# Low-rank projections of a gated-residual and recurrent kernel: two passes on a stationary block of high and low columns side by side, in place of three passes on two blocks

## The chip, the cores and the metric

One Trainium2 chip, one core. The metric is the device time of one execution in microseconds (us); lower is better. Five engines work side by side: TensorE (PE), VectorE (DVE), ScalarE (ACT), GpSimd (POOL) and SyncE (SP, which here only issues DMAs). Each runs its own instructions in program order, and they wait for each other by semaphores.

## The reference

Inputs are x (16 x 512 x 512, batch, time, features) and a conditioning vector for each of the 16 batch rows. With R = 8 and every product in float32:

```python
w = gelu(layernorm(cond) @ W1 + bias1) @ W2 + bias2      # 16 x 16384
a1, b1, a2, b2 = [t.reshape(B, D, R) for t in split(w, 4)]
u   = einsum('btd,bdr->btr', x, a2)                      # rank 8, other factors for every batch row
mid = gelu(x @ base_down + einsum('btr,blr->btl', u, b2))
v   = einsum('blr,btl->btr', b1, mid)
out = mid @ base_up.T + einsum('bkr,btr->btk', a1, v)
x1  = 2 * x + out
h_t = tanh(x1[:, t] @ Wx + b + h_(t-1) @ Wh)             # 512 steps, h_(-1) = cond
y   = x1 + h
```

## The kernel before

**Two streams on one TensorE.** The 512 time steps form 16 chunks of 32 (TC = 32). For each step the recurrence needs `h @ Wh`: 32 small matmuls (`quadrant`, L839, 128x32, float16 parts), then VectorE's `tensor_reduce` into `z` (L634, two halves), ScalarE's `tanh` (L450, two halves), and VectorE's split of h into a high and a low float16 part (L639 and L642, for each half), after which the next step's 32 matmuls may start. This chain is serial over all 512 steps. Everything else of the reference (the "bulk" of the next chunk: transposes of x, u, mid, v, out, x1 @ Wx) is cut into pieces and put into the 32 slots of the chunk before, so that TensorE does a piece of bulk between the recurrence matmuls of one step and those of the next. The function `chunk(c, par, ...)` exists once per engine; its loop over `t` is the slot number, and all order is written out by hand by tables: `XT_SLOT`, `Y_SLOT`, `U_SLOT = (2, 3, 3, 4)`, `V_SLOT = (14, 14, 15, 15)`, and `MID_SLOTS`, `OUT_SLOTS`, `XW_SLOTS` (slots from 4, 16 and 25 on). Chunk -1 (bulk of chunk 0, no recurrence) runs first and chunk 15 has recurrence alone. So chunks 0 to 14, fifteen of them, hold both streams.

**Precision.** A product in full precision is made from three float32r passes on high and low parts, `PASSES = ((HI, HI), (HI, LO), (LO, HI))`, activation part first, weight part second.

**Low-rank products.** `rank_in(out_bank, fac_s, src, k)` (L802 to L810) computes u (from `a2_s` and `act_s`) and v (from `b1_s` and `mid_s`). The 16 batch rows are two groups of 8; 8 rows x rank 8 = 64 columns of factors, which `factor` writes twice side by side (REPS = 2), so a stationary block has 128 columns: 64 and the same 64 again. For every k tile there are 2 groups x 3 passes = 6 matmuls of 256 columns (L807). The result holds all batch rows' factors against every row's activations; a mask keeps the block diagonal.

**VectorE after u and v** (L688 to L705, once in slot 4 for u and once in slot 15 for v): in the last slot of the matmuls it waits for them (`u_mm` or `v_mm`), reads one column (`seen`, L693), and takes the masked values out of PSUM into `rank` (`copy_predicated`, L694); in the slot after that it rounds (`rank_hi`, L697) and makes `rank_s` with `scalar_tensor_tensor` (L703): partitions 0 to 63 of `rank_s` get the high part (written as float32r, `negsel` is 0 there) and partitions 64 to 127 the low part (`rank` less `rank_hi`, `negsel` is -1 there). In program order the L694 of a slot stands ahead of the next step's L634, and L697 and L703 ahead of the L634 after that.

**Other names used below.** L790 and L778 are the preparation of the factors from W2 (the first 180 us), L574 VectorE's low part of a W2 tile, L610 and L611 the split of a factor tile. In chunk -1 ScalarE makes `wx_s` high (L470, slot 6), GpSimd then makes its low part (L381). `WH_MAX` (slot 17) is VectorE's maximum over Wh (L662 to L664), for which TensorE waits at L907. L821 are the matmuls that add the low-rank part from `rank_s` into mid and out; they wait for `rank_done`. L649, L711 and L715 are VectorE's 128x512 operations for x low, x whole and mid low. L437 places the next step's x part into PSUM on ScalarE. L429 and L462 are plain ScalarE copies from PSUM.

Of the kernel before, what the change touches and what calls it, by code (L numbers as in the profile page):

```python
# [5 lines left out]
P = 128  # L6
# [3 lines left out]
U32 = mybir.dt.uint32  # L10
# [77 lines left out]
def build(nc: bass.Bass, x, cond, down, up, gamma, beta, w1, bias1, w2, bias2, wx, wh, b, y):  # L88
# [15 lines left out]
    with ExitStack() as ctx:  # L104
# [14 lines left out]

        a2_s = sb("a2_s", [P, 2, KT, GROUPS, P], F32R)  # L120
        b1_s = sb("b1_s", [P, 2, KT, GROUPS, P], F32R)

# [13 lines left out]
        gel = sb("gel", [P, 2, COLS])  # L136
        rank = sb("rank", [P, COLS])
        rank_hi = sb("rank_hi", [P, COLS], F32R)
        rank_s = sb("rank_s", [P, COLS], F32R)
        mask = sb("mask", [P, COLS], U32)  # L140
        mask_b = sb("mask_b", [P, 2, GB])
        mask_i = sb("mask_i", [P, GB], U32)
        negsel = sb("negsel", [P, 1])
        ident = sb("ident", [P, P])
        z = sb("z", [P, KT, B])
        hf = sb("hf", [P, 4, KT, B])
        hs = sb("hs", [P, KT, PARTS, B], F16)
        seen = sb("seen", [P, 1])
        h0s = sb("h0s", [P, KT, PARTS, B])
# [83 lines left out]
        xhi_done = sem("xhi_done")  # L233
        xlo_done = sem("xlo_done")
        rank_sel = sem("rank_sel")
        rank_rnd = sem("rank_rnd")
# [162 lines left out]
        def _(act):  # L399
# [41 lines left out]
            def chunk(c, par, recur=True, bulk_on=True, y_on=True):  # L441
                nxt, np_ = c + 1, 1 - par if recur else par
                for t in range(TC):
# [27 lines left out]
                    if not recur and t == WH_HI:  # L471
                        act.wait_ge(scl_done, 1)
                        nc.scalar.activation(wh_s[:, 0], stage[:, 1], ACT.Identity, scale=w_scale).then_inc(wh_hi, 1)
                    for m in tile_at(MID_AT, t):
                        act.wait_ge(mid_mm, nxt * KT + m + 1)
                        need(act, mid_done, nxt * KT + m - 1)
                        if m == 0:
                            need(act, out_mm, nxt * KT)
                        nc.scalar.activation(gel[:, m % 2], bulk[:, BANK_MID[m], :], ACT.Gelu)
                        nc.scalar.activation(mid_s[:, HI, m], bulk[:, BANK_MID[m], :],  # L480
                                             ACT.Gelu).then_inc(gel_done, 1)
# [32 lines left out]
        def _(dve):  # L514
# [40 lines left out]

            nc.vector.memset(negsel[0:P // 2, :], 0.0)
            nc.vector.memset(negsel[P // 2:P, :], -1.0)
            nc.vector.memset(rank[:], 0.0)
# [4 lines left out]
            for g in range(GROUPS):  # L563
                last = nc.vector.tensor_copy(mv[:, g], mask_i[:].rearrange("p (b o) -> p b o", o=1)
                                             .broadcast_to([P, GB, TC]))
            link(last)
# [32 lines left out]
            def split_factor(n):  # L599

                q, dt = W2_TILES[n]
                if q in (1, 2):
                    dst = (b1_s if q == 1 else a2_s)[:, :, dt].rearrange("p s g n -> p s (g n)")
                    src = fac[:, n % 2].rearrange("p g e b r -> p (g e b r)")
                    dve.wait_ge(fac_done, n + 1)
                else:
                    dst = (a1_s if q == 0 else b2_s)[:, :, :, dt * P:(dt + 1) * P]
                    src = turned(n).rearrange("p (g n) -> p g n", g=GROUPS)
                    dve.wait_ge(fac_tr, (n % 8) - 3 if n < 8 else (n - 12) + 5)
# [17 lines left out]
            def chunk(c, par, recur=True, bulk_on=True, y_on=True):  # L627
                nxt, np_ = c + 1, 1 - par if recur else par
                for t in range(TC):
# [58 lines left out]
                    for e, last_slot, mm, bank in ((0, U_SLOT[-1], u_mm, BANK_U), (1, V_SLOT[-1], v_mm, BANK_V)):  # L688

                        if t == last_slot:  # L690
                            dve.wait_ge(mm, nxt + 1)

                            nc.vector.tensor_copy(seen[:], bulk[:, bank, 0:1])  # L693
                            nc.vector.copy_predicated(rank[:], mask[:], bulk[:, bank, :]).then_inc(rank_sel, 1)  # L694
                        if t == last_slot + 1:
                            dve.wait_ge(rank_sel, 2 * nxt + e + 1)
                            nc.vector.tensor_copy(rank_hi[:], rank[:]).then_inc(rank_rnd, 1)  # L697
                            dve.wait_ge(rank_rnd, 2 * nxt + e + 1)
                            if e == 0:
                                need(dve, out_mm, nxt * KT)  # L700
                            else:
                                dve.wait_ge(mid_mm, (nxt + 1) * KT)
                            nc.vector.scalar_tensor_tensor(out=rank_s[:], in0=rank_hi[:].bitcast(F32),  # L703
                                                           scalar=negsel[:, 0:1], in1=rank[:], op0=ALU.mult,
                                                           op1=ALU.add).then_inc(rank_done, 1)  # L705
                    for k in tile_at(XALL_AT, t):
# [25 lines left out]
        def _(pe):  # L732
# [69 lines left out]
            def rank_in(out_bank, fac_s, src, k):  # L802


                for g in range(GROUPS):
                    for p, (a, w) in enumerate(PASSES):
                        last = nc.tensor.matmul(bulk[:, out_bank, g * GC:(g + 1) * GC], fac_s[:, w, k, g, :],  # L807
                                                src[:, a, k, g * GC:(g + 1) * GC], start=(k == g == p == 0),
                                                stop=(k == KT - 1 and p == len(PASSES) - 1), skip_group_check=True)
                return last  # L810
# [158 lines left out]
```

## Time and profile before

| | us |
|---|---|
| median of 3 runs (1451.06 to 1454.4) | 1451.15 |
| the profiled execution's own time | 1452.22 |
| its span in the trace | 1450.4 |
| TensorE busy, share of the span | 1410.9, 97% |
| TensorE weight loads | 1165.9, 80% |
| VectorE busy | 1018.5, 70% |
| ScalarE busy | 712.3, 49% |
| GpSimd busy | 205.3, 14% |
| mean granted TensorE clock, share of 2.4 GHz | 0.962 |

The time outside the span is the launch. Shares of busy time are sums over the whole execution; a matmul's end is modelled, so matmuls in a row overlap in the record and a busy TensorE is not one at its peak. In the timeline, rows of one engine that follow each other are merged (x12 is twelve instructions), the first number is the start and the second how long the merged row lasts, and the square brackets hold the idle time of the engine ahead of the row and what ended it.

### The profile page before, as it was taken

What the parts mean: (1) busy time and instruction counts of PE and PEld (TensorE: products, weight loads), DVE (VectorE), ACT (ScalarE), POOL (GpSimd) and SP (SyncE); (2) the same over time, 40 slices, a digit from 0 to 9 for tenths busy, and PEclk for the clock granted to TensorE, in tenths of its full rate; (3) what the DMA queues carried; (4) which work ended last, traced back from release to release, by engine and by line L of the source; (5) the groups of instructions that cost most, each with busy time, mean ns of one, the idle gap of its engine ahead of it and who ended that gap; (6) DMA issues with size and microseconds to landing.
All of it is one profiled execution on the core that took longest, in us unless ns stands there. A gap on an engine that the chain in (4) does not pass through costs nothing.

```text
span 1450.4 us, 50764 instructions
## 1 busy us (share of the span) xinstructions
PE 1410.9 (97%) x21164; PEld 1165.9 (80%) x21164; DVE 1018.5 (70%) x3698; ACT 712.3 (49%) x2526; POOL 205.3 (14%) x525
## 2 busy tenths in 40 slices
PE   6999999999999999999999999999999999999995
PEld 4566688888888888888888888888888888888864
DVE  5856465767676768686777777776767676767663
ACT  4544324454545455454545454545454545454542
POOL 0100010111111111111111111111111111111111
PEclk9766689999999999999999999999999999999998
DMA  8666500001010101010101010101010000100000
GB/s 314 213 210 204 164 29 31 2 24 39 16 47 7 56 2 61 2 61 2 61 2 60 3 61 2 58 6 49 14 41 22 31 31 24 39 9 25 5 30 30
DMA packets 38836, 75.69 MB, mean 52 GB/s; under 512 B 3249, under 2 KB 3265, under 8 KB 38609
## 3 DMA queue, kind: packets, MB, share of 16 engines
q1 hardware_dynamic: 38608, 72.46, 14.8%
q8 instruction: 167, 2.74, 0.8%
q14 instruction: 61, 0.49, 0.1%
HBM read 55.68 MB, written 16.78 MB: 50 GB/s over the span
## 4 chain that ended last, share of the span: by engine, by line
PE 93%; DVE 3%; ACT 2%; issue 1%; DMA 0%; SPq 0%; ACTq 0%; POOLq 0%; POOL 0%; DVEq 0%
PE bulk L818 38%; PE rec L839 28%; PE bulk L807 7%; PE bulk L790 5%; PE bulk L821 4%; PE rec L778 4%; PE bulk L868 2%; PE bulk L884 2%; ACT hf L450 1%; DVE z L634 1%; ACT rec L437 1%; PE bulk L747 0%; DVE mid_s L574 0%; DVE act_s L574 0%; DMA work<-in_L_cond_W_dram 0%
## 5 line engine op out<-in xcount | busy, mean ns | idle before, releaser
L839 PEld LDWEIGHTS rec<-hs,wh_s 128*128 128x128 f16 x16352 | 449.6, 96 | 121.4 <-DVE hs L642 64.8
L450 ACT ACTIVATE hf<-z,scl 128x32 f32<-128x32 f32 x1024 | 273.6, 315 | 541.0 <-DVE z L634 536.9
L839 PE MATMUL rec<-hs,wh_s 128*128 128x32 f16 x16352 | 500.3, 177 | 8.4 <-ACT rec L437 4.0
L634 DVE TENSOR_REDUCE z<-rec 128x32 f32<-128x96 f32 x1024 | 229.6, 256 | 171.2 <-PE rec L839 149.2
L393 POOL TENSOR_TENSOR work<-work,hf 128x64 f32<-128x64 f32 x512 | 194.5, 380 | 1044.2 <-ACT hf L450 1044.2
L639 DVE TENSOR_SCALAR hs<-hf 128x32 f16<-128x32 f32 x1024 | 268.5, 262 | 103.1 <-ACT hf L450 103.0
L642 DVE SCALAR_TENSOR_TENSOR hs<-hf,hs 128x32 f16<-128x32 f32 x1024 | 197.7, 193 | 35.3
L818 PE MATMUL bulk<-act_s,down_s 128*128 128x512 f32 x768 | 217.9, 407 | 0.0
L818 PE MATMUL bulk<-mid_s,up_s 128*128 128x512 f32 x768 | 215.7, 407 | 0.0
L818 PE MATMUL bulk<-act_s,wx_s 128*128 128x512 f32 x768 | 203.4, 404 | 0.0
L437 ACT ACTIVATE rec<-work 128x32 f32<-128x32 f32 x1008 | 182.2, 211 | 0.0
L818 PEld LDWEIGHTS bulk<-act_s,wx_s 128*128 128x128 f32 x768 | 136.0, 188 | 24.2
L818 PEld LDWEIGHTS bulk<-mid_s,up_s 128*128 128x128 f32 x768 | 132.8, 188 | 19.0
L818 PEld LDWEIGHTS bulk<-act_s,down_s 128*128 128x128 f32 x768 | 131.7, 188 | 17.7
L778 PEld LDWEIGHTS rec<-fold,work 32*128 32x128 f32 x256 | 62.0, 329 | 6.9 <-issue 6.9
L409 ACT CAST act_s<-work 128x2048 fp32r<-128x2048 f32 x16 | 30.4, 1898 | 69.0 <-issue 34.0
L778 PE MATMUL rec<-fold,work 32*128 32x16 f32 x256 | 63.6, 388 | 0.0
L790 PE MATMUL bulk<-act_s,h_s 128*32 128x512 f32 x128 | 56.0, 610 | 5.0 <-issue 3.9
L807 PE MATMUL bulk<-act_s,a_s 128*128 128x256 f32 x384 | 57.3, 293 | 0.0
L649 DVE TENSOR_TENSOR act_s<-bulk,act_s 128x512 fp32r<-128x512 f32 x64 | 43.9, 687 | 14.8 <-ACT act_s L459 14.8
L807 PE MATMUL bulk<-mid_s,b_s 128*128 128x256 f32 x384 | 53.3, 289 | 0.0
L489 ACT ACTIVATE work<-bulk,bs,scl 128x512 f32<-128x512 f32 x48 | 37.0, 774 | 29.8 <-PE bulk L818 29.8
(121 smaller groups left out, 1196.4 us busy)
## 6 DMA issues: line engine op xcount, KB each, us to landing
work<-in_L_cond_W_dram SPq DMA_DIRECT2D x33, 1024.0 KB, 5.7
work<-in_x_dram SPq DMA_DIRECT2D x64, 256.0 KB
out_dram<-work SPq DMA_DIRECT2D x64, 256.0 KB
stage<-in_L_cond_base_up_dram SPq DMA_DIRECT2D x1, 1024.0 KB, 14.7
stage<-in_L_cond_base_down_dram SPq DMA_DIRECT2D x1, 1024.0 KB, 8.7
stage<-in_L_cond_Wx_dram SPq DMA_DIRECT2D x1, 1024.0 KB, 12.8
stage<-in_L_cond_Wh_dram SPq DMA_DIRECT2D x1, 1024.0 KB, 14.9
bias2T<-in_L_cond_bias_dram SPq DMA_DIRECT2D x4, 16.0 KB, 2.1
```

The lines of the kernel that those rows point to most:

```text
L393: nc.gpsimd.tensor_tensor(xs, xs, hf[:, t % 4], ALU.add).then_inc(sum_done, 1)
L437: nc.scalar.activation(R[f][:, :, PARTS, :], xw[:, par].rearrange("p k (b t) -> p k b t", t=TC)[:, f * HT:(f + 1) * HT, :, t], ACT.Copy).t ...
L450: nc.scalar.activation(hf[:, t % 4, half], z[:, half], ACT.Tanh, scale=inv).then_inc(tanh_done, 1)
L634: nc.vector.tensor_reduce(z[:, f * HT:(f + 1) * HT], R[f].rearrange("p m j b -> p m b j"), AX.X, ALU.add).then_inc(z_done, 1)
L639: nc.vector.tensor_scalar(hs[:, half, 0, :], hf[:, t % 4, half], H_SCALE, None, ALU.mult).then_inc(hi_done, 1)
L642: nc.vector.scalar_tensor_tensor(out=hs[:, half, 1, :], in0=hf[:, t % 4, half], scalar=H_SCALE, in1=hs[:, half, 0, :], op0=ALU.mult, op1=A ...
L778: last = nc.tensor.matmul(rec[:, n % 2, r * B:(r + 1) * B], wv[:, :, r], fold[:], start=True, stop=True)
L790: last = nc.tensor.matmul(bulk[0:2 * B, 2 + n % 2, :], h_s[:, k].rearrange("p s b -> p (s b)"), w2_s[n % 2][:, part, k, :], start=(part == ...
L807: last = nc.tensor.matmul(bulk[:, out_bank, g * GC:(g + 1) * GC], fac_s[:, w, k, g, :], src[:, a, k, g * GC:(g + 1) * GC], start=(k == g = ...
L818: mm = nc.tensor.matmul(bulk[:, banks[m], :], w_s[:, w, k, m * P:(m + 1) * P], src[:, a, k, :], start=(i in starts), stop=(i in ends), ski ...
L821: mm = nc.tensor.matmul(bulk[:, banks[m], k * GC:(k + 1) * GC], rank_f[:, -1 - p, k, m * P:(m + 1) * P], rank_s[:, k * GC:(k + 1) * GC], s ...
L839: last = nc.tensor.matmul(R[fo][:, m, 0:PARTS, :], wh_s[:, q, k, n * P:(n + 1) * P], hs[:, k, :, :], start=(m == k == q == 0), stop=(k == ...
```

## The change

`a2_s` and `b1_s` lose their axis of high and low parts. The 128 columns of one stationary block are now the 64 high columns and the 64 low columns side by side, and `rank_in` makes two passes on it, with the activation's high part and its low part, 4 matmuls per k tile in place of 6. Partitions 0 to 63 of the result hold the sum with the high factors, 64 to 127 that with the low ones, and the two halves must be added: ScalarE copies partitions 64 to 127 from PSUM into `both` (64 partitions), VectorE adds partitions 0 to 63 to it, selects by the mask into `rank` (now 64 partitions, both operands in SBUF), and in the next slot writes the high part to partitions 0 to 63 of `rank_s` and the low part to 64 to 127. `seen`, `negsel` and `rank_hi` go. Two semaphores come, `rank_low` (ScalarE to VectorE) and `rank_sum` (VectorE's add to its select).

```diff
-        a2_s = sb("a2_s", [P, 2, KT, GROUPS, P], F32R)
-        b1_s = sb("b1_s", [P, 2, KT, GROUPS, P], F32R)
+        a2_s = sb("a2_s", [P, KT, GROUPS, P], F32R)
+        b1_s = sb("b1_s", [P, KT, GROUPS, P], F32R)
...
@@ ScalarE, chunk: behind place and the copies of y, ahead of the gelu of mid
+                    for e, last_slot, mm, bank in ((0, U_SLOT[-1], u_mm, BANK_U), (1, V_SLOT[-1], v_mm, BANK_V)):
+                        if t == last_slot:
+                            act.wait_ge(mm, nxt + 1)
+                            need(act, rank_sel, 2 * nxt + e)
+                            nc.scalar.copy(both[:], bulk[P // 2:P, bank, :]).then_inc(rank_low, 1)
...
@@ VectorE, split_factor
-                    dst = (b1_s if q == 1 else a2_s)[:, :, dt].rearrange("p s g n -> p s (g n)")
-                    src = fac[:, n % 2].rearrange("p g e b r -> p (g e b r)")
+                    dst = (b1_s if q == 1 else a2_s)[:, dt].rearrange("p g (s n) -> p s g n", s=2)
+                    src = fac[:, n % 2, :, 0].rearrange("p g b r -> p g (b r)")
...
@@ VectorE, chunk
                         if t == last_slot:
-                            dve.wait_ge(mm, nxt + 1)
-                            nc.vector.tensor_copy(seen[:], bulk[:, bank, 0:1])
-                            nc.vector.copy_predicated(rank[:], mask[:], bulk[:, bank, :]).then_inc(rank_sel, 1)
+                            dve.wait_ge(rank_low, 2 * nxt + e + 1)
+                            nc.vector.tensor_tensor(both[:], both[:], bulk[0:P // 2, bank, :],
+                                                    ALU.add).then_inc(rank_sum, 1)
+                            dve.wait_ge(rank_sum, 2 * nxt + e + 1)
+                            nc.vector.copy_predicated(rank[:], mask[:], both[:]).then_inc(rank_sel, 1)
                         if t == last_slot + 1:
                             dve.wait_ge(rank_sel, 2 * nxt + e + 1)
-                            nc.vector.tensor_copy(rank_hi[:], rank[:]).then_inc(rank_rnd, 1)
-                            dve.wait_ge(rank_rnd, 2 * nxt + e + 1)
                             if e == 0:
                                 need(dve, out_mm, nxt * KT)
                             else:
                                 dve.wait_ge(mid_mm, (nxt + 1) * KT)
-                            nc.vector.scalar_tensor_tensor(out=rank_s[:], in0=rank_hi[:].bitcast(F32),
-                                                           scalar=negsel[:, 0:1], in1=rank[:], op0=ALU.mult,
-                                                           op1=ALU.add).then_inc(rank_done, 1)
+                            nc.vector.tensor_copy(rank_s[0:P // 2, :], rank[:]).then_inc(rank_rnd, 1)
+                            dve.wait_ge(rank_rnd, 2 * nxt + e + 1)
+                            nc.vector.tensor_tensor(rank_s[P // 2:P, :], rank[:], rank_s[0:P // 2, :].bitcast(F32),
+                                                    ALU.subtract).then_inc(rank_done, 1)
...
@@ TensorE, rank_in
-                    for p, (a, w) in enumerate(PASSES):
-                        last = nc.tensor.matmul(bulk[:, out_bank, g * GC:(g + 1) * GC], fac_s[:, w, k, g, :],
-                                                src[:, a, k, g * GC:(g + 1) * GC], start=(k == g == p == 0),
-                                                stop=(k == KT - 1 and p == len(PASSES) - 1), skip_group_check=True)
+                    for a in (HI, LO):
+                        last = nc.tensor.matmul(bulk[:, out_bank, g * GC:(g + 1) * GC], fac_s[:, k, g, :],
+                                                src[:, a, k, g * GC:(g + 1) * GC], start=(k == g == a == 0),
+                                                stop=(k == KT - 1 and a == LO), skip_group_check=True)
```

The order on VectorE around u (slots 4 and 5) of a chunk with both streams, before; line numbers are those of the kernel before:

```order
L639 TENSOR_SCALAR hs<-hf 128x2x16
L642 SCALAR_TENSOR_TENSOR hs<-hf,hs 128x2x16
L693 COPY seen<-bulk 128x1
L694 COPY_PREDICATED rank<-mask,bulk 128x512
L634 TENSOR_REDUCE z<-rec 128x32 x2
L639 TENSOR_SCALAR hs<-hf 128x2x16
L642 SCALAR_TENSOR_TENSOR hs<-hf,hs 128x2x16
L639 TENSOR_SCALAR hs<-hf 128x2x16
L642 SCALAR_TENSOR_TENSOR hs<-hf,hs 128x2x16
L697 CAST rank_hi<-rank 128x512
L703 SCALAR_TENSOR_TENSOR rank_s<-rank_hi,negsel,rank 128x512
L634 TENSOR_REDUCE z<-rec 128x32 x2
```

The same place in the changed kernel, whose line numbers are 3 higher from the recurrence on:

```order
L642 TENSOR_SCALAR hs<-hf 128x2x16
L645 SCALAR_TENSOR_TENSOR hs<-hf,hs 128x2x16
L695 TENSOR_TENSOR both<-both,bulk 64x512
L698 COPY_PREDICATED rank<-mask,both 64x512
L637 TENSOR_REDUCE z<-rec 128x32 x2
L642 TENSOR_SCALAR hs<-hf 128x2x16
L645 SCALAR_TENSOR_TENSOR hs<-hf,hs 128x2x16
L642 TENSOR_SCALAR hs<-hf 128x2x16
L645 SCALAR_TENSOR_TENSOR hs<-hf,hs 128x2x16
L705 CAST rank_s<-rank 64x512
L707 TENSOR_TENSOR rank_s<-rank,rank_s 64x512
L637 TENSOR_REDUCE z<-rec 128x32 x2
```

Two long operations now stand ahead of the first `z` where one long and one tiny one stood; around v (slots 15 and 16) it is the same. On ScalarE the place is chunk -1, from the last copies of the W2 preparation to the first gelu of mid, before:

```order
L429 COPY work<-bulk 32x512 x3
L459 CAST act_s<-bulk 128x512 x4
L470 CAST wx_s<-stage 128x2048
L479 ACTIVATE gel<-bulk 128x512
L480 ACTIVATE mid_s<-bulk 128x512
```

and in the changed kernel:

```order
L429 COPY work<-bulk 32x512 x3
L459 CAST act_s<-bulk 128x512 x4
L478 COPY both<-bulk 64x512
L470 CAST wx_s<-stage 128x2048
L484 ACTIVATE gel<-bulk 128x512
L485 ACTIVATE mid_s<-bulk 128x512
```

The copy of u's lower half, which waits for `u_mm`, stands ahead of the cast of `wx_s`, whose end releases GpSimd's L381.

## Rows read from the trace of the kernel before

**Rows 1.** The page's chain that ended last, by line.

```profile
PE bulk L818 38%; PE rec L839 28%; PE bulk L807 7%; PE bulk L790 5%; PE bulk L821 4%; PE rec L778 4%; PE bulk L868 2%; PE bulk L884 2%; ACT hf L450 1%; DVE z L634 1%; ACT rec L437 1%; PE bulk L747 0%; DVE mid_s L574 0%; DVE act_s L574 0%; DMA work<-in_L_cond_W_dram 0%
```

**Rows 2.** Timeline, chunk 15, one step: start us, us, engine, line, instructions, idle before.

```profile
1391.34 0.46 DVE L634 TENSOR_REDUCE z<-rec 128x32 f32<-128x96 f32 x2 [0.46 <-PE rec L839]
...
1392.45 0.94 PEld L839 LDWEIGHTS rec<-hs,wh_s 128*128 128x128 f16 x32 [0.59 <-DVE hs L642]
...
1393.33 0.46 DVE L634 TENSOR_REDUCE z<-rec 128x32 f32<-128x96 f32 x2 [0.46 <-PE rec L839]
```

**Rows 3.** Timeline, chunk 5: z ahead of slots 3 and 4, recurrence matmuls behind slot 6.

```profile
621.97 0.46 DVE L634 TENSOR_REDUCE z<-rec 128x32 f32<-128x96 f32 x2 [0.18 <-PE rec L839]
...
624.30 0.46 DVE L634 TENSOR_REDUCE z<-rec 128x32 f32<-128x96 f32 x2 [0.19 <-PE rec L839]
...
630.40 0.86 PEld L839 LDWEIGHTS rec<-hs,wh_s 128*128 128x128 f16 x32 [0.28 <-DVE hs L642]
```

**Rows 4.** Timeline, chunk 5, slots 14 to 17 (around v).

```profile
647.05 0.46 DVE L634 TENSOR_REDUCE z<-rec 128x32 f32<-128x96 f32 x2 [0.75 <-PE rec L839]
...
649.37 1.50 PEld L807 LDWEIGHTS bulk<-mid_s,b_s 128*128 128x128 f32 x12
649.38 0.46 DVE L634 TENSOR_REDUCE z<-rec 128x32 f32<-128x96 f32 x2
...
650.12 0.36 ACT L437 ACTIVATE rec<-work 128x32 f32<-128x32 f32 x2
...
650.91 0.87 PEld L839 LDWEIGHTS rec<-hs,wh_s 128*128 128x128 f16 x32
...
651.11 0.16 DVE L693 COPY seen<-bulk 128x1 f32<-128x1 f32 x1 [0.17 <-PE bulk L807]
651.18 0.73 DVE L694 COPY_PREDICATED rank<-mask,bulk 128x512 f32<-128x512 uint32 x1
...
651.81 0.40 DVE L634 TENSOR_REDUCE z<-rec 128x32 f32<-128x96 f32 x2
...
653.26 0.42 DVE L697 CAST rank_hi<-rank 128x512 fp32r<-128x512 f32 x1
653.71 0.75 DVE L703 SCALAR_TENSOR_TENSOR rank_s<-rank_hi,negsel,rank 128x512 fp32r<-128x512 f32 x1
...
654.38 0.42 DVE L634 TENSOR_REDUCE z<-rec 128x32 f32<-128x96 f32 x2
...
655.50 0.95 PEld L839 LDWEIGHTS rec<-hs,wh_s 128*128 128x128 f16 x32 [0.28 <-DVE hs L642]
```

**Rows 5.** Lines L429 and L649: count, ns shortest/median/longest, first and last start, form.

```profile
L429 ACT COPY work<-bulk x32: 565/570/575, 25.2 to 177.1; 32x512 f32<-32x512 f32 x32
L649 DVE TENSOR_TENSOR act_s<-bulk,act_s x64: 680/685/693, 182.7 to 1303.5; 128x512 fp32r<-128x512 f32 x64
```

**Rows 6.** Timeline, VectorE at the start: a write to partitions 64 to 127, and the next.

```profile
9.16 0.06 DVE L557 MEMSET negsel<- 64x1 f32 x1
9.37 0.48 DVE L558 MEMSET rank<- 128x512 f32 x1 [0.15 <-issue]
```

**Rows 7.** Timeline, chunk -1: ScalarE, GpSimd, VectorE and TensorE.

```profile
189.19 1.91 ACT L470 CAST wx_s<-stage 128x2048 fp32r<-128x2048 f32 x1
191.18 4.60 POOL L381 TENSOR_TENSOR wx_s<-stage,wx_s 128x2048 fp32r<-128x2048 f32 x1 [134.60 <-ACT wx_s L470]
192.22 0.16 DVE L693 COPY seen<-bulk 128x1 f32<-128x1 f32 x1 [0.89 <-PE bulk L807]
193.94 2.13 DVE L697 CAST rank_hi<-rank 128x512 fp32r<-128x512 f32 x1
196.91 0.74 PE L821 MATMUL bulk<-rank_s,b_s 128*128 128x256 f32 x4 [0.38 <-DVE rank_s L703]
215.68 0.27 PE L907 MATMUL rec<-ident,wmax 128*1 128x128 f32 x1 [1.12 <-DVE wmax L664]
```

**Rows 8.** Windows at the end: us, busy by engine, granted clock, DMA share, GB/s.

```profile
1436.00:1439.00 3.00, 0.55 (x6) 0.31 (x3) 0.00 (x0) 1.41 (x3) 0.00 (x0) 0.96 0.15 16
```

More of the change, by code:

```diff
@@ L136, in build @@
         gel = sb("gel", [P, 2, COLS])
-        rank = sb("rank", [P, COLS])
-        rank_hi = sb("rank_hi", [P, COLS], F32R)
+        both = sb("both", [P // 2, COLS])
+        rank = sb("rank", [P // 2, COLS])
         rank_s = sb("rank_s", [P, COLS], F32R)
-        mask = sb("mask", [P, COLS], U32)
+        mask = sb("mask", [P // 2, COLS], U32)
         mask_b = sb("mask_b", [P, 2, GB])
         mask_i = sb("mask_i", [P, GB], U32)
-        negsel = sb("negsel", [P, 1])
         ident = sb("ident", [P, P])
@@ L147, in build @@
         hs = sb("hs", [P, KT, PARTS, B], F16)
-        seen = sb("seen", [P, 1])
         h0s = sb("h0s", [P, KT, PARTS, B])
@@ L234, in build @@
         xlo_done = sem("xlo_done")
+        rank_low = sem("rank_low")
+        rank_sum = sem("rank_sum")
         rank_sel = sem("rank_sel")
@@ L553, in _ @@
             nc.vector.tensor_copy(h0s[:, :, 0, :], h0)
-            nc.vector.memset(negsel[0:P // 2, :], 0.0)
-            nc.vector.memset(negsel[P // 2:P, :], -1.0)
             nc.vector.memset(rank[:], 0.0)
@@ L563, in _ @@
             for g in range(GROUPS):
-                last = nc.vector.tensor_copy(mv[:, g], mask_i[:].rearrange("p (b o) -> p b o", o=1)
-                                             .broadcast_to([P, GB, TC]))
+                last = nc.vector.tensor_copy(mv[:, g], mask_i[0:P // 2, :].rearrange("p (b o) -> p b o", o=1)
+                                             .broadcast_to([P // 2, GB, TC]))
             link(last)
```

## The prediction

> **What bounds the kernel now.** I read the page's chain first: 77% of it is the matmuls of L818, L839, L807 and L821 [rows 1], with L807, the line that the change shortens, at 7%. That is an average, so the next view is the step. In chunk 15, which has almost no bulk, a step takes 2.00 us from one z to the next, 1.11 from z to the next recurrence matmuls and 0.88 from these to z [rows 2]. This is the floor of the serial chain. In chunks 0 to 14 the timeline shows longer steps: 2.33 in slot 3 [rows 3], 2.33 in slot 14 [rows 4], with TensorE full. So a slot can lose matmul time only down to the floor. And VectorE runs in order: whatever stands ahead of z in its program can delay the step, whatever TensorE does. In slot 15 z came 0.90 after the recurrence matmuls began, right behind the select L694, and in slot 16 the step took 2.57, because L697 and L703 stand ahead of z [rows 4]. So the places to cost are slots 2 to 6 for u and 14 to 17 for v, step by step.
>
> **What TensorE saves.** Twelve L807 matmuls fill from 649.37 to the recurrence matmuls at 650.91, 0.128 each [rows 4]. A third goes: 0.26 in slot 2 (two of six), 0.51 in slots 3, 14 and 15 (four of twelve), 0.26 in slot 4. That is 2.05 per chunk, 31 us over the fifteen, if none of it met a floor.
>
> **What VectorE gets.** Before, z of the next step followed 0.63 behind the start of L694 [rows 4]. Now ScalarE's copy must end, then an add, then the select.
> - The copy, 64x512 from PSUM: the nearest row is 32x512 from PSUM, 0.570 [rows 5]; taken as 0.58.
> - The add has the form of L649 (one operand in PSUM), 0.685 [rows 5]. Its partitions are half, but time goes by columns: the 32-partition copy still takes over 1 ns a column. Between two operations that wait for each other lie 0.03, as between L697 and L703 [rows 4].
> - The select with its operands in SBUF is not in the trace. Above, 0.73 as L694 from PSUM; below, 0.42 as the cast L697, which has one input and both sides in SBUF [rows 4]. It has two inputs as L649 has, so I take 0.69, and the next operation starts 0.60 after it.
> - In the slot after: cast 0.42 as now, and a subtraction, 0.69 (L649) for 0.75 (L703).
> - That subtraction writes to partitions 64 to 127. The one place where the trace shows such a write with an operation behind it has that operation start 0.15 after the write's end [rows 6], while z starts 0.08 ahead of the end of L703 (653.71 + 0.75 against 654.38) [rows 4]. I take 0.04 behind the end, between the two, so z comes 2.64 behind the z before, where it was 2.57.
>
> The Trainium skill, page "VectorE: DVE Perf Modes", section "Two Vector instructions with no wait between them", says that an instruction whose operand starts in another group of 32 partitions than the last one's is held until all earlier ones have finished. By it the overlap is lost, and the row at 9.37 [rows 6] agrees; without it my sum below would be about 3.5 us less.
>
> **u, in the times of chunk 5.** Slot 2 gives 0.26. Slot 3 is cut by VectorE's L649 at its end to about 2.06, so it gives 0.27, and z of slot 4 moves from 624.30 [rows 3] to 623.77. ScalarE is free 1.02 behind z (650.12 + 0.36 against 649.38, less 0.08 of overlap) [rows 4], and the four matmuls of slot 4 are done by then. Copy to 1.60, add from 1.64 to 2.33, select from 2.36, next z at 2.97: 626.74. Then 2.64: 629.38. The recurrence matmuls behind slot 6 start 1.11 later, 630.49, where they started at 630.40 [rows 3]; TensorE alone would be ready one full slot, 2.30 (650.91 to 655.50 over two [rows 4]), behind the matmuls of 626.74 + 1.11, at 630.15. So u, with five slots of shortened or equal matmul work, comes out at **+0.09**: the whole saving of slots 2 to 4 is eaten. In chunk 0 slot 2 is not TensorE's (no y yet), once +0.3.
>
> **v.** Slot 14 falls to the chain: recurrence matmuls at 647.05 + 1.18, z at 649.11 to 649.18 for 649.38. TensorE's last v matmul was seen by VectorE at 651.11, 0.20 behind the next matmuls' start [rows 4]; with 0.35 less in slot 14 (648.23 for 650.91 - 2.33), 0.51 less in slot 15 and 0.08 for the slower recurrence group it is seen at about 650.32. Copy to 650.91, add 650.95 to 651.64, select from 651.67, z at 652.27 for 651.81. Then 2.63 (ending as above): 654.90 for 654.38. Recurrence matmuls at 656.02 for 655.50 [rows 4]: **+0.52**. TensorE would have been ready at 655.7. Behind this its slots are full, and a delay stays.
>
> Sum of the fifteen chunks: 15 x 0.61 + 0.3 = **+9.5**.
>
> **Chunk -1.** ScalarE's new copy waits for u and stands ahead of L470. L470 started at 189.19 and took 1.91; GpSimd's L381 followed at 191.18 and took 4.60; the cast L697, 0.42 elsewhere, took 2.13 and ended 0.29 behind the end of L381; TensorE then waited for the pair, to 196.91 [rows 7]. VectorE saw the end of u at 192.22 [rows 7]. Now u, a third of 24 matmuls shorter, ends 1.1 sooner, the copy runs from 191.15 to 191.73, L470 ends at 193.56, L381 runs from 193.64 to 198.24. The cast is due at 193.90, behind L381's start, so it ends at 198.5, the subtraction at 199.26, and TensorE resumes at 199.3, 2.4 late. The maximum over Wh follows v on VectorE and TensorE already waited 1.12 for it [rows 7], so the matmuls saved in v give nothing either; the longer chain there makes it 2.6. The Trainium skill, "SBUF — State Buffer", section "Who interferes with whom", says that a cast in the two-port mode and GpSimd lock each other out for a whole instruction. If the cast were not locked out it would be done by 194.4 and this term would be near 0.2, not 2.6; the 2.13 us row is its trace. TensorE idles about 3.9 us there. At the end of the execution the granted clock fell from 2.4 to 1.2 GHz 0.24 before 1439, some 2.2 us after the last matmul (0.96 over 3 us) [rows 8]. A fall here costs half of what is then done at 1.2 GHz: I add 1.0, within 0 and 2.5. **+3.6**.
>
> **Costed at nothing.** The halved factor splits (L610, L611) lie in the preparation beside a full TensorE. The memsets that go lie ahead of a wait for data. The added ScalarE copy ends before the next tanh is due, in a gap of 1.3 us (from 650.48 to the z at 651.81 [rows 4]); that the tanh waits for z, not for ScalarE, is its cover, and the copy's own length is in the chain above.
>
> **Sum:** 9.5 + 3.6 = +13.1 us. Against the profiled execution, 1452.22, that is 1465.3; that execution was 1.1 above the median of the runs, 1451.15, from which I forecast **1464**. A measurement of this kernel can tell about 0.3%, 4.4 us, from no change.
>
> **Rivals.**
> - *TensorE's saving pays.* It decides from the point where z of slot 5 comes by 2.30 behind that of slot 4 (TensorE ready at 623.77 + 1.11 + 2.30 = 627.18, less 1.11), where I have 2.97. If operations on 64 partitions took half (copy 0.29, add and select 0.34, cast 0.21), u would give 0.9 and v 0.6, about 23 us less, with the term of chunk -1 some 1430. For it: the matmuls are 77% of the chain. Against: a 32-partition copy still takes 0.570 [rows 5]. Smaller savings of this kind, to 1446, belong here too. 0.10.
> - *The select is fast,* 0.42: 0.27 less at either place, u -0.18, v +0.25, 1.1 over fifteen chunks, with 0.3 and 3.6 about 1456. 0.14.
> - *Nothing is held behind the write to partitions 64 to 127:* z 0.12 earlier, 0.06 to 0.10 per place carried through, u about 0 and v +0.39: 1460 to 1461. The same time comes if the cast in chunk -1 gets ahead of L381. 0.22.
> - *The forecast,* 1462 to 1466: 0.42. *Worse,* a select of 0.75, a hold of 0.15, a later copy and the clock's 2.5: 1466 to 1470. 0.12.
> - *The preparation shifts.* There too GpSimd runs an L381, beside VectorE's L574, which has two operands in SBUF; with the shorter L610 and L611 ahead of it, L574 starts some 0.2 sooner and may get ahead of it. What that gives back lies between 0 and one such operation, 4.60 [rows 7]; I take 2 at most for what TensorE sees. This only widens the low end.
>
> So faster by over 0.3% 0.10, within 0.3% (to 1455.5) 0.13, slower 0.77. The range of eight in ten takes in the fast select with some of the preparation's gain below and most of the worse case above: 1454 to 1469.
>
> **What would show it.** L807 should have 512 rows in place of 768. The step of slot 4 should take about 2.97 and that of slot 5 2.64, those of slots 15 and 16 3.1 and 2.63; slots 3 and 14 should fall to 2.05 to 2.15. From slot 7 to 13 and from slot 18 on steps should be as before, and a whole chunk about 0.6 longer. In chunk -1 the cast should take over 4 us. The prediction is wrong if the new select takes under 0.5, if z follows the add and select closer than 0.6, or if GpSimd's L381 starts behind the cast.

## The result, and the profile after

The changed kernel takes 1468.9 us (median of 4 runs, 1463.47 to 1471.55) against 1451.11 us; the ratio is 1.0112, with a 95% interval of 1.008 to 1.0144. It is slower, within the range that was forecast but at its upper end, and above the 1462 to 1466 that the prediction held most likely. The profiled execution is the fastest of the four, 1463.47 us with a span of 1461.8. Why the others lie 5 to 8 us above it is a question of its own, answered in part below.

The page's first part and chain, to be read against the table of before and [rows 1]; the first line is the chain by engine before, the rest is after:

```profile
PE 93%; DVE 3%; ACT 2%; issue 1%; DMA 0%; SPq 0%; ACTq 0%; POOLq 0%; POOL 0%; DVEq 0%
...
PE 1401.4 (96%) x20908; PEld 1142.9 (78%) x20908; DVE 1028.2 (70%) x3696; ACT 730.4 (50%) x2558; POOL 206.2 (14%) x525
...
PE 72%; DVE 14%; ACT 10%; issue 2%; DMA 0%; SPq 0%; ACTq 0%; POOLq 0%; POOL 0%; DVEq 0%
PE bulk L821 31%; PE rec L842 22%; PE bulk L793 6%; ACT hf L450 5%; PE bulk L824 4%; PE rec L781 4%; PE bulk L810 2%; DVE z L637 2%; DVE act_s L652 2%; DVE hs L642 2%; ACT rec L437 2%; DVE rank L698 2%; DVE both L695 2%; DVE rank_s L707 2%; ACT both L478 1%
```

TensorE has 256 matmuls fewer and its share of the chain fell from 93% to 72%; the chain now runs through VectorE's and ScalarE's operations of each step, among them the four new ones (L478, L695, L698, L707).

u in chunk 5, slots 4 and 5 and the z that ends slot 5, timeline (line numbers are now 3 higher):

```profile
628.40 0.41 DVE L637 TENSOR_REDUCE z<-rec 128x32 f32<-128x96 f32 x2
629.13 0.36 ACT L437 ACTIVATE rec<-work 128x32 f32<-128x32 f32 x2
629.51 0.58 ACT L478 COPY both<-bulk 64x512 f32<-64x512 f32 x1
629.81 0.97 PE L842 MATMUL rec<-hs,wh_s 128*128 128x32 f16 x32
630.13 0.68 DVE L695 TENSOR_TENSOR both<-both,bulk 64x512 f32<-64x512 f32 x1 [0.18 <-ACT both L478]
630.62 1.64 PE L821 MATMUL bulk<-act_s,down_s 128*128 128x512 f32 x6
630.84 0.74 DVE L698 COPY_PREDICATED rank<-mask,both 64x512 f32<-64x512 uint32 x1
631.48 0.40 DVE L637 TENSOR_REDUCE z<-rec 128x32 f32<-128x96 f32 x2
632.57 1.05 PE L842 MATMUL rec<-hs,wh_s 128*128 128x32 f16 x32 [0.31 <-ACT rec L437]
632.92 0.41 DVE L705 CAST rank_s<-rank 64x512 fp32r<-64x512 f32 x1
633.37 0.69 DVE L707 TENSOR_TENSOR rank_s<-rank,rank_s 64x512 fp32r<-64x512 f32 x1
634.09 0.42 DVE L637 TENSOR_REDUCE z<-rec 128x32 f32<-128x96 f32 x2
```

The recurrence matmuls of the next step had begun at 629.81. In [rows 2] z follows them by 0.88, which would be 630.7 here, but z came at 631.48, behind add and select. TensorE ended its bulk matmuls at 632.26 and stood idle for 0.31 us until 632.57. Around v, chunk 5, slots 14 to 16, the places of [rows 4]:

```profile
651.88 0.46 DVE L637 TENSOR_REDUCE z<-rec 128x32 f32<-128x96 f32 x2 [0.74 <-PE rec L842]
654.02 0.41 DVE L637 TENSOR_REDUCE z<-rec 128x32 f32<-128x96 f32 x2
655.20 0.58 ACT L478 COPY both<-bulk 64x512 f32<-64x512 f32 x1
655.82 0.68 DVE L695 TENSOR_TENSOR both<-both,bulk 64x512 f32<-64x512 f32 x1 [0.27 <-ACT both L478]
656.53 0.76 DVE L698 COPY_PREDICATED rank<-mask,both 64x512 f32<-64x512 uint32 x1
657.18 0.40 DVE L637 TENSOR_REDUCE z<-rec 128x32 f32<-128x96 f32 x2
658.28 1.04 PE L842 MATMUL rec<-hs,wh_s 128*128 128x32 f16 x32 [0.64 <-ACT rec L437]
```

I took the time from one z to the next for all 512 steps from the timelines. Medians over chunks 1 to 13, in us:

| slot | 2 | 3 | 4 | 5 | 6 | 14 | 15 | 16 | 17 | 18 | chunk |
|---|---|---|---|---|---|---|---|---|---|---|---|
| before | 2.44 | 2.33 | 2.31 | 2.59 | 2.06 | 2.34 | 2.43 | 2.57 | 2.00 | 2.40 | 75.56 |
| changed | 2.20 | 2.06 | 3.08 | 2.59 | 2.05 | 2.13 | 3.17 | 2.59 | 2.00 | 2.41 | 76.24 |

All other slots agree within 0.04. From the z that opens chunk 0 to that which opens chunk 15 it is 1133.65 us before (237.26 to 1370.91) and 1144.16 now (238.11 to 1382.27), +10.5.

Chunk -1, the timeline rows that answer to [rows 7], the matmuls of u first:

```profile
184.57 2.46 PE L810 MATMUL bulk<-act_s,a_s 128*128 128x256 f32 x16
187.07 0.58 ACT L478 COPY both<-bulk 64x512 f32<-64x512 f32 x1 [1.96 <-PE bulk L810]
187.56 1.90 ACT L470 CAST wx_s<-stage 128x2048 fp32r<-128x2048 f32 x1
189.54 4.53 POOL L381 TENSOR_TENSOR wx_s<-stage,wx_s 128x2048 fp32r<-128x2048 f32 x1 [131.55 <-ACT wx_s L470]
189.82 4.53 DVE L705 CAST rank_s<-rank 64x512 fp32r<-64x512 f32 x1
195.13 0.93 PE L824 MATMUL bulk<-rank_s,b_s 128*128 128x256 f32 x4 [3.74 <-DVE rank_s L707]
207.63 0.74 PE L810 MATMUL bulk<-mid_s,b_s 128*128 128x256 f32 x4 [0.47 <-DVE mid_s L718]
216.54 0.27 PE L910 MATMUL rec<-ident,wmax 128*1 128x128 f32 x1 [2.42 <-DVE wmax L667]
```

and its windows (us, busy by engine, granted clock, DMA share, GB/s):

```profile
190.00:192.00 2.00, 1.39 (x7) 0.81 (x5) 2.00 (x1) 0.00 (x0) 2.00 (x1) 1.00 0.26 102
192.00:194.00 2.00, 0.00 (x0) 0.00 (x0) 2.00 (x1) 0.00 (x0) 2.00 (x1) 1.00 0.26 102
194.00:196.00 2.00, 0.87 (x5) 0.87 (x6) 1.93 (x4) 0.00 (x0) 0.07 (x1) 0.88 0.26 102
196.00:198.00 2.00, 2.00 (x7) 1.52 (x6) 1.19 (x3) 1.08 (x2) 0.00 (x0) 0.50 0.13 51
198.00:200.00 2.00, 2.00 (x10) 1.78 (x9) 0.51 (x1) 0.68 (x2) 0.00 (x0) 0.77 0.00 0
```

From the first matmul of u to the z that opens chunk 0 it is 48.5 us before (188.75 to 237.26) and 53.5 now (184.57 to 238.11), +5.0. The cast of u's rank values (L705) lasted as long as GpSimd's L381 beside it, 4.53 us, TensorE idled 3.74, its granted clock fell to 1.2 GHz (0.50) behind the pause, and TensorE waited 2.42 instead of 1.12 for the maximum over Wh.

But u starts 4.2 us sooner than before (184.57 for 188.75), which is why the profiled execution is only 11 us slower than the profiled one before. So three terms are to be tested: the loops (+10.5), chunk -1 (+5.0), the preparation (-4.2 here).

### The profile page after: what moved, and what is told of

The parts are those of the page before. It is cut to its first block, busy times and chain, and to the rows that moved or that the text cites. A ratio compares the mean times of both kernels' runs of the same rounds, so it can differ in the third digit from the quotient of the medians.

```text
span 1461.8 us, 50313 instructions
## 1 busy us (share of the span) xinstructions
PE 1401.4 (96%) x20908; PEld 1142.9 (78%) x20908; DVE 1028.2 (70%) x3696; ACT 730.4 (50%) x2558; POOL 206.2 (14%) x525
## 4 chain that ended last, share of the span: by engine, by line
PE 72%; DVE 14%; ACT 10%; issue 2%; DMA 0%; SPq 0%; ACTq 0%; POOLq 0%; POOL 0%; DVEq 0%
PE bulk L821 31%; PE rec L842 22%; PE bulk L793 6%; ACT hf L450 5%; PE bulk L824 4%; PE rec L781 4%; PE bulk L810 2%; DVE z L637 2%; DVE act_s L652 2%; DVE hs L642 2%; ACT rec L437 2%; DVE rank L698 2%; DVE both L695 2%; DVE rank_s L707 2%; ACT both L478 1%
## 5 line engine op out<-in xcount | busy, mean ns | idle before, releaser
L842 PEld LDWEIGHTS rec<-hs,wh_s 128*128 128x128 f16 x16352 | 455.8, 96 | 153.2 <-DVE hs L645 104.7
L842 PE MATMUL rec<-hs,wh_s 128*128 128x32 f16 x16352 | 508.1, 177 | 25.2 <-ACT rec L437 19.2
L821 PE MATMUL bulk<-act_s,down_s 128*128 128x512 f32 x768 | 218.1, 407 | 0.0
L821 PE MATMUL bulk<-mid_s,up_s 128*128 128x512 f32 x768 | 215.2, 406 | 0.0
L821 PE MATMUL bulk<-act_s,wx_s 128*128 128x512 f32 x768 | 202.2, 403 | 0.0
L437 ACT ACTIVATE rec<-work 128x32 f32<-128x32 f32 x1008 | 181.6, 210 | 0.2 <-issue 0.2
L821 PEld LDWEIGHTS bulk<-act_s,wx_s 128*128 128x128 f32 x768 | 136.0, 188 | 23.1
L821 PEld LDWEIGHTS bulk<-mid_s,up_s 128*128 128x128 f32 x768 | 132.8, 188 | 18.9
L821 PEld LDWEIGHTS bulk<-act_s,down_s 128*128 128x128 f32 x768 | 132.5, 189 | 17.8
L484 ACT ACTIVATE gel<-bulk 128x512 f32<-128x512 f32 x64 | 38.0, 594 | 28.8 <-PE bulk L824 26.7
L718 DVE TENSOR_TENSOR mid_s<-gel,mid_s 128x512 fp32r<-128x512 f32 x64 | 43.8, 684 | 7.2 <-ACT mid_s L485 7.2
## 6 DMA issues: line engine op xcount, KB each, us to landing
stage<-in_L_cond_Wh_dram SPq DMA_DIRECT2D x1, 1024.0 KB, 15.1
```

The source lines that it names most:

```text
L437: nc.scalar.activation(R[f][:, :, PARTS, :], xw[:, par].rearrange("p k (b t) -> p k b t", t=TC)[:, f * HT:(f + 1) * HT, :, t], ACT.Copy).t ...
L821: mm = nc.tensor.matmul(bulk[:, banks[m], :], w_s[:, w, k, m * P:(m + 1) * P], src[:, a, k, :], start=(i in starts), stop=(i in ends), ski ...
L842: last = nc.tensor.matmul(R[fo][:, m, 0:PARTS, :], wh_s[:, q, k, n * P:(n + 1) * P], hs[:, k, :, :], start=(m == k == q == 0), stop=(k == ...
```

## Experiments

**The changed kernel again.** No edit.

> The changed kernel once more. Theory: its times fall into groups, because in the preparation VectorE's L577 (51.30 us in the profile shown) and GpSimd's L381 (51.45 us) start 0.15 us apart and who starts first holds the shared port. Where L577 starts first the time is near the profiled 1463.5 us; where L381 starts first, L577 takes over 6 us, as it did in the kernel before, and the time is 4 to 8 us longer. If this profile shows a long execution, L577 at about 51 us takes over 6 us in it. Rival: the spread comes from TensorE's clock in chunk -1 alone; then L577 takes 2.3 us in every profile and the granted clock between 194 and 205 us is what differs.

1466.3 us median of six runs (1460.66 to 1469.42); ratio 1.0084 (1.0067 to 1.0101). The profile caught the longest, 1469.42. VectorE's rows from the place where GpSimd came first and held it up (the expectations speak of the port that the two share):

```profile
53.00 4.63 DVE L614 TENSOR_TENSOR a_s<-fac,a_s 128x128 fp32r<-128x128 f32 x1
57.56 2.28 DVE L577 TENSOR_TENSOR act_s<-work,act_s 128x2048 fp32r<-128x2048 f32 x1
```

GpSimd's L381 had started at 52.95, 0.05 us ahead of L614, and here already L614, 0.29 us elsewhere, was held for 4.63. u started at 190.35 instead of 184.57. In the first profile VectorE's L577 was ahead by 0.15 us and it was GpSimd that waited:

```profile
51.30 2.28 DVE L577 TENSOR_TENSOR act_s<-work,act_s 128x2048 fp32r<-128x2048 f32 x1
51.45 6.54 POOL L381 TENSOR_TENSOR down_s<-stage,down_s 128x2048 fp32r<-128x2048 f32 x1 [49.06 <-ACT down_s L433]
```

The theory holds in kind, though the victim was another line than I wrote. In the profile of the kernel before, L381 was first, at 51.88, and L574 started 0.21 us behind it at 52.09 and took 6.63. In the changed kernel either can be first. What that is worth does not follow from these two profiles alone, because their granted clocks between 30 and 80 us differ too (see below). The loops were the same, 76.25 a chunk; chunk -1 took 53.6 us (190.35 to 243.93).

**The kernel before, its first L381 held back.**

```diff
                 pool.wait_ge(w_hi, n + 1)
+                if n == 0:
+                    pool.wait_ge(w2_lo, 9)
```

> The kernel before, with GpSimd's first L381 held until VectorE's ninth low part of W2 is done, so that it never takes the port from it. Theory: L574 at about 52 us takes 2.28 us instead of 6.63, TensorE's waits there go, and chunk -1 starts about 4 us sooner; 1447 us for 1451.1. Rival (the port is no cost to TensorE): no change within 1 us.

1448.53 us, ratio 0.9965 (0.9953 to 0.9977). By the medians the kernel before lost 4.0 us here (1452.49 in the same series). u starts at 182.53 in the profile, which caught the fastest run; the expected 1447 was missed by 1.5, within the scatter of the runs (1446.4 to 1449.1).

**The changed kernel, the same hold.**

> The changed kernel with the same hold on GpSimd. Theory: its times close up to within 1 to 2 us around 1463 us, as every execution now starts chunk -1 early. Against the kernel before with the same hold it is 15 to 16 us slower: 15 chunks x 0.68 and 0.5 for chunk 0 make 10.7, chunk -1 makes 5.1. Rival (clock in chunk -1 alone): the spread of 8 us stays.

1463.63 us (1461.11 to 1466.32), ratio 1.0074 (1.0062 to 1.0086). Against the kernel above it is 15.1 us slower, as 10.7 + 5.1 asked. The spread fell from 8.8 us to 5.2, not to the 1 to 2 that I had written: who is first explains at most part of it. What is left lies in the preparation as well and goes with TensorE's granted clock there. Three profiles of changed kernels that hold back both of GpSimd's L381 (the experiments below) have the same preparation, and in none of them GpSimd delays VectorE in it:

| changed kernel with both holds | granted clock, 30 to 40 us | 60 to 80 us | 80 to 100 us | u starts, us |
|---|---|---|---|---|
| as it is | 0.83 | 0.91 | 0.83 | 181.91 |
| work spread | 0.83 | 0.83 | 0.66 | 184.32 |
| without copy and add | 0.69 | 0.67 | 0.67 | 186.76 |

The sooner the clock falls, the later u starts, by up to 4.9 us with no hold-up by GpSimd. The second profile of the changed kernel without any hold had nearly the clock of the last row (0.70, 0.67, 0.67), and its u started at 190.35. So at nearly the same clock 3.6 us are left for who is first, one profile against one. What makes the clock fall sooner in one execution than in another no run here shows.

**In addition ScalarE's cast of wx ahead of the copy of u in chunk -1.**

```diff
-                    if not recur and t == MID_AT[0] - 1:
+                    if not recur and t == U_SLOT[-1]:
                         act.wait_ge(stage_in[0], 32)
```

> As the one above, with ScalarE's cast of wx_s moved ahead of the new copy of u in chunk -1 (the order that the kernel before had). Theory: GpSimd's second L381 starts 2 us earlier relative to the cast L705, which is then held for about 2 us and not 4.5, TensorE's wait ahead of L824 shrinks from 3.7 us to under 1.5, its clock does not fall, and the time is 3 to 4 us shorter than in the kernel above; the loops of chunks 0 to 14 stay at 76.24 us each. Rival (the chain copy, add, select, cast alone makes the wait): under 1 us shorter.

1464.51 us: no gain, the expected 3 to 4 us were wrong. VectorE and GpSimd in that profile, and behind them the same pair in the kernel before with the first hold:

```profile
184.82 4.60 POOL L383 TENSOR_TENSOR wx_s<-stage,wx_s 128x2048 fp32r<-128x2048 f32 x1 [125.86 <-ACT wx_s L472]
186.24 3.77 DVE L700 COPY_PREDICATED rank<-mask,both 64x512 f32<-64x512 uint32 x1
...
184.96 4.62 POOL L383 TENSOR_TENSOR wx_s<-stage,wx_s 128x2048 fp32r<-128x2048 f32 x1 [125.41 <-ACT wx_s L472]
186.07 0.75 DVE L696 COPY_PREDICATED rank<-mask,bulk 128x512 f32<-128x512 uint32 x1
```

Now it is the select that is held, 3.77 us for 0.75. In the kernel before with the first hold the select read PSUM and ran through in 0.75 (186.07) beside the same operation of GpSimd (184.96 to 189.58; L381 is L383 in these two). The new select has two operands in SBUF. So undoing the order alone cannot undo the term: TensorE's wait shrank from 3.76 to 2.65 us only, behind it the granted clock still fell (0.50 from 194 to 196), and it fell a second time behind the wait for the maximum (0.50 from 214 to 216).

**Both of GpSimd's L381 held, in the changed kernel and in the one before.**

```diff
                 if n == 0:
                     pool.wait_ge(w2_lo, 9)
+                else:
+                    pool.wait_ge(rank_done, 2)
```

> The changed kernel with both of GpSimd's L381 kept off VectorE: the first as before, the second (low part of wx) held until rank_s of v is done in chunk -1. Theory (the shared port makes chunk -1 long, directly and through the clock): the cast takes 0.42 us instead of 4.53, TensorE does not wait ahead of L824 for more than 0.5 us, its granted clock stays at 1.00 through chunk -1, and the time falls by about 5 us, to 1458 to 1459. Rival: the longer chain of copy, add and select alone sets chunk -1; then under 2 us.

> The kernel before with the same two holds on GpSimd. Theory: TensorE waited only 0.4 us for the cast there, so the gain over the kernel before with the first hold (1448.5 us) is under 1 us. Its distance to the changed kernel with both holds should be the loops alone: 15 x 0.68 + 0.5 = 10.7 us, within 1.5.

1459.22 us for the changed kernel (4.4 less than with the first hold alone; 5 was expected), 1448.6 for the one before (unchanged, as expected). In the changed kernel's profile the cast takes 0.41, TensorE no longer waits ahead of the matmuls of L824 and its granted clock stays at 1.00 from 186 to 214 us. From the first matmul of u to chunk 0 it is now 48.0 us (181.91 to 229.92), against 47.9 in the kernel before with both holds (185.77 to 233.66). So GpSimd beside VectorE, with the clock that fell behind the pause, is the whole term of chunk -1. The hold itself costs both kernels about as much: the first step of chunk 0 takes 3.53 us (3.41 in the kernel before with both holds) where it took 2.92. What is left between the two kernels is 10.6 us; the loops alone were to give 10.7.

**Without copy and add.** Built on the kernel with both holds. The select reads partitions 0 to 63 of the bank directly, and the sum over the low columns of the factors is left out.

```diff
-                            dve.wait_ge(rank_low, 2 * nxt + e + 1)
-                            nc.vector.tensor_tensor(both[:], both[:], bulk[0:P // 2, bank, :],
-                                                    ALU.add).then_inc(rank_sum, 1)
-                            dve.wait_ge(rank_sum, 2 * nxt + e + 1)
-                            nc.vector.copy_predicated(rank[:], mask[:], both[:]).then_inc(rank_sel, 1)
+                            dve.wait_ge(mm, nxt + 1)
+                            nc.vector.copy_predicated(rank[:], mask[:], bulk[0:P // 2, bank, :]).then_inc(rank_sel, 1)
```

> The changed kernel with both holds, without ScalarE's copy and VectorE's add: the select reads partitions 0 to 63 of the bank directly. It leaves out the sum over the low columns of the factors. Theory (copy and add ahead of z are what costs): the step of slot 4 falls from 3.08 to about 2.1 us, that of slot 15 from 3.16 to about 2.1, z of slots 5 and 16 stays at 2.6, a chunk takes about 74.2 us instead of 76.24 (75.56 before), some 30 us less in all, so about 1428 us. Rival (TensorE's new pairs of matmuls or the write to partitions 64 to 127 cost the time): the chunk stays over 75.5.

1430.3 us (1429.74 to 1430.81), ratio 0.9843 (0.9828 to 0.9858). Slot 4 takes 2.22 and slot 15 2.08, slots 5 and 16 stay at 2.63 and 2.60, a chunk takes 74.36. The write to partitions 64 to 127 is still there, so it is not what costs; copy and add are: 1.88 us a chunk, 28 us in all.

**The complete computation with VectorE's work spread over the slots.** Also with both holds.

```diff
-XALL_AT = (6, 7, 9, 11)
+XALL_AT = (7, 9, 11, 13)
...
+                        step = 1 if recur else 0
                         if t == last_slot:
                             dve.wait_ge(rank_low, 2 * nxt + e + 1)
                             nc.vector.tensor_tensor(both[:], both[:], bulk[0:P // 2, bank, :],
                                                     ALU.add).then_inc(rank_sum, 1)
+                        if t == last_slot + step:
                             dve.wait_ge(rank_sum, 2 * nxt + e + 1)
                             nc.vector.copy_predicated(rank[:], mask[:], both[:]).then_inc(rank_sel, 1)
-                        if t == last_slot + 1:
+                        if t == last_slot + step + 1:
```

> The changed kernel with both holds, complete, with VectorE's work spread: add in the last slot of the matmuls (as now), select one slot later, cast and subtraction another slot later, and the sums of x whole (L714) in slots 7, 9, 11, 13 in place of 6, 7, 9, 11; chunk -1 as it was. Theory: with one operation of 0.7 us a slot VectorE ends before TensorE does, so slots 4 and 15 take about 2.35 us, slots 5 and 16 under 2.3, and slots 6 and 17 take 2.6, of which TensorE's backlog hides most. A chunk takes 74.1 us, about 32 us less in all: 1426 to 1430 us, faster than both kernels. Rival (what counts is VectorE's total, not its place): no gain over 5 us.

1429.44 us (1427.09 to 1431.0), ratio 0.9837 (0.9823 to 0.9851): 1.6% faster than the kernel before, and as fast as the kernel that leaves copy and add out. The same operations, one or two slots apart, in its timeline:

```profile
615.71 0.68 DVE L700 TENSOR_TENSOR both<-both,bulk 64x512 f32<-64x512 f32 x1 [0.18 <-ACT both L482]
616.31 0.41 DVE L641 TENSOR_REDUCE z<-rec 128x32 f32<-128x96 f32 x2
617.67 0.97 PE L848 MATMUL rec<-hs,wh_s 128*128 128x32 f16 x32
617.76 0.73 DVE L704 COPY_PREDICATED rank<-mask,both 64x512 f32<-64x512 uint32 x1
618.48 0.46 DVE L641 TENSOR_REDUCE z<-rec 128x32 f32<-128x96 f32 x2
619.94 0.41 DVE L711 CAST rank_s<-rank 64x512 fp32r<-64x512 f32 x1
```

Slot 4 takes 2.33, 5 2.17, 6 2.62, 15 2.41, 16 2.08, 17 2.61, a chunk 74.32. TensorE's row at 617.67 shows no idle time ahead of it.

**The same spreading without any hold on GpSimd.**

> The changed kernel with VectorE's work spread as in the experiment before, but with GpSimd left as it was (no holds). Theory: the spreading is worth the same 15 x 1.92 us (74.32 for 76.24) and chunk -1 and the preparation are as in the changed kernel: 1466 to 1469 less 29 make 1436 to 1440 us, with a wide spread of 5 to 8 us. Rival (the spreading needs the holds): the chunk stays above 75.

1437.65 us (1434.9 to 1441.87), ratio 0.9897 (0.9879 to 0.9915), a chunk 74.33. As expected: the two add up, the spreading being worth some 29 us and the holds 8. In this profile L381 was first by 0.15 us and L577 took 6.64.

**The kernel before with both holds and only L697 and L703 spread.**

```diff
-                        if t == last_slot + 1:
+                        if t == last_slot + (2 if recur else 1):
```

(with the same `XALL_AT`)

> The kernel before with both holds, its three passes and its select from PSUM, and only L697 and L703 one slot later (slots 6 and 17) and the sums of x whole in slots 7, 9, 11, 13. Theory: before, TensorE's backlog already hid VectorE's work (the recurrence matmuls behind slot 6 were ready within 0.02 us of the chain), so spreading gives it nothing: 1447 to 1449 us, chunk 75.4 to 75.6. Rival (the gain of the spread kernel comes from spreading alone, not from the matmuls that the change saves): 1430 to 1440 us.

1446.33 us (1441.92 to 1448.17), ratio 0.9953 (0.9935 to 0.997); a chunk takes 75.43. The median is 2.3 below the 1448.6 without spreading, just under what I had written, and the runs of the two overlap (1441.92 to 1448.17, 1446.95 to 1449.41); the steps give 0.13 a chunk, 2.0 in all. So spreading alone is worth about 2 us; the other 1.1 us a chunk (75.43 to 74.32) is what the two passes save once VectorE is out of the way.

## Why the prediction came out as it did

**Where the time fell.** The median of 1468.9 lies in what the prediction called "worse" (1466 to 1470, chance 0.12). Of the four causes that it names there, the select of 0.75 and the later copy came true, and the clock cost more than its central value; the hold did not (0.03, not 0.15).

**The loops: right in mechanism, 1.0 short.** Forecast +9.5, measured +10.5. Slots 2 to 6 of u give +0.24 a chunk (forecast +0.09), slots 14 to 18 of v +0.55 (+0.52), and all others together -0.11, where I had expected no change: 0.68 for 0.61. Slots 3 and 14 fell to 2.06 and 2.13, as written. Slots 4 and 15 took 3.08 and 3.17, forecast 2.97 and 3.1, for two small reasons that the rows above show. The select took 0.747 (median of 32), not 0.69: my upper bound of 0.73, from L694, was itself too low. And in u ScalarE's copy began 0.02 behind the end of L437, where I had let it start 0.08 ahead, as ScalarE's copies of y do. The add took 0.679 for 0.685 and the copy 0.584 for 0.58, and the operations on 128 partitions took 0.685 (L649) and 0.584 (L462), so on both engines half the partitions cost the full time, which rules out the rival in which TensorE's saving pays by cheaper operations. Slots 5 and 16 took 2.59 for 2.64.

**The write to partitions 64 to 127: right.** z starts at 634.09, 0.03 behind the end of L707 (633.37 + 0.69), where it started 0.08 ahead of the end of L703 [rows 4]. That agrees with the hold that the Trainium skill describes in "VectorE: DVE Perf Modes", section "Two Vector instructions with no wait between them", and with the value of 0.04 that I took. The shorter subtraction (0.69 for 0.75) pays for about half of these 0.11, and slot 5 is unchanged at 2.59. The experiment without copy and add agrees that next to nothing of what the change costs lies here: with the write still in place slots 5 and 16 took 2.63 and 2.60, within 0.04 of the kernel before.

**Chunk -1: right in mechanism, +3.6 forecast, +5.0 measured.** The order of ScalarE's copy and cast, the blocked cast and TensorE's pause of 3.74 us (forecast 3.9) came as worked out, and the clock fell. The mis-sized terms are the clock and what lies behind it. From L821 [rows 7] or L824 to v's first matmul it was 8.9 us before (196.91 to 205.79) and is 10.4 now (195.13 to 205.56): 1.5 and not 1.0 for the clock. And v saves less than I had let it, 0.2 us for a third of 24 matmuls (205.56 to 208.21, where it was 205.79 to 208.67): TensorE, being quicker, waits 0.47 us in the middle of it for mid low (the row at 207.63), so the longer chain behind it shows as 2.42 against 1.12 at the maximum over Wh. The experiment with both holds shows that the whole term goes when GpSimd is kept away.

**The shared port: what I knew of it was half.** The Trainium skill, "SBUF — State Buffer", section "Who interferes with whom", says that a VectorE instruction with both inputs in SBUF contends with a GpSimd instruction that reads SBUF, not only a two-port cast. I used the second half of it for the cast and missed the first for the new select, which the order experiment then ran into: 3.77 us for 0.75.

**The preparation: priced too low and left out of the forecast.** I had put it at 0 to 2 us on the low end only. By the medians it is worth 4.0 in the kernel before (1448.53 for 1452.49), and in the changed kernel either engine can be first. The granted clock of the preparation, which the forecast left out too, moves u by up to 4.9 more. That the profiled execution (1463.5) sits near my forecast of 1464 is luck: its u started 4.2 sooner, which offset a sum that was 2.4 us too small (1452.2 + 15.5 - 4.2 = 1463.5), and how much of the 4.2 is GpSimd and how much the clock is not separated. With 15.5 instead of 13.1 the sum would have given 1466.6, which the second series has (1466.3). The 2.3 us by which the first series lies above it are not traced, since only its shortest run has a profile.

## What to carry to other kernels

In a loop whose steps are set by a serial chain through several engines, an operation on the vector engine can be free or cost most of its length, depending on the slot that it stands in: copy and add, 1.26 us together, cost 0.94 at each of their two places when bunched. Count what each slot has to spare on that engine before saving work on another, and put at most that much ahead of the chain's next instruction; here, with GpSimd out of the way, the same operations made the kernel 10.6 us slower when bunched and left it 19 us faster when spread by one slot. And when an operand moves from PSUM to SBUF, look at what GpSimd does beside it.

## What the runs showed of the hardware that I had not expected

- A `copy_predicated` from SBUF, 64x512, took 0.747 us, no faster than that from PSUM, 128x512 (0.73). Beside a GpSimd operation on SBUF it took 3.77; the form from PSUM took 0.75 beside the same.
- Where VectorE and GpSimd start 0.05 to 0.15 us apart, either can be first: L577 took 2.28 or 6.64 us, or the 0.29 us operation ahead of it 4.63. Two profiles at nearly the same granted clock had u 3.6 us apart by that.
- The granted clock of the first 100 us differs between profiles of kernels whose preparation is the same: 0.91 or 0.67 between 60 and 80 us, and u 4.9 us later with the lower one.
- A pause of 3.74 us of TensorE was followed by a granted clock of 0.88, 0.50 and 0.77 in three windows of 2 us from 194 us on (it ended at 195.13), one of 2.65 us that ended at 191.87 by 0.84, 0.50 and 0.81 from 192 on, while one of 2.45 us was followed by a fall in one profile (that with the cast of wx moved) and by none in those with the first hold and with both.
